# Moving the second projection item of each attention step behind the weighted sums, and adding two identity products at the head of each alignment block

### What does this kernel compute?

```python
def nw_value(theta, A):                # the alignment; its gradient by theta is what is wanted
    def step(carry, d):                # one anti-diagonal
        ...
        v = jax.nn.logsumexp(jnp.stack([diag, up, left]), axis=0)
        new = jnp.where(valid, th + v, NEG)
...
aln = jax.vmap(jax.grad(nw_value, argnums=0))(theta, A)

qkv = xn @ W_qkv.T                     # the attention; xn is a twice normalised input
...
ac = jnp.einsum('bhqd,bhkd->bhqk', qu, k)
bd = rel_shift(jnp.einsum('bhqd,khd->bhqk', qv, p))
attn = jax.nn.softmax((ac + bd) / jnp.sqrt(jnp.float32(DK)), axis=-1)
out = jnp.einsum('bhqk,bhkd->bqhd', attn, v).reshape(b, t, d)
return out @ W_out.T + b_out
```

### What does the change do?

In the alignment, `warm(k)` is put ahead of the sums of every block but the first: it waits for `s_ln` and multiplies the identity by four copies of itself, 512 columns, two times, into `psum[2]`; nothing reads the result. In the attention, `turn_sums` goes directly behind `turn_s`, and the second item (`queries`, the first `keys`, the second `values`) goes from between `turn_sums` and `scores` to the end of the step, behind `weighted`. ScalarE's copies of these items go to the next step, behind `copy_sums` and ahead of `exponentials`.

```diff
@@ TensorE, alignment
+                    def warm(k):
+
+                        pe.wait_ge(s_ln, k)
+                        for _ in range(2):
+                            pe.matmul(psum[2][:, 0:512], ident[:, :], view(ident[:, :], 0, [[0, 4], [1, 128]]), start=True, stop=True)
+
                     pe.wait_ge(s_ths, NCH)
                     turn(0, 0)
                     turn(0, 1)
                     for k in range(NBLK):
+                        if k:
+                            warm(k)
                         for q in range(4):
                             sums(k, q)
@@ TensorE, attention
                         for b in range(GB):
                             turn_s(g, b)
 
+                            if b:
+                                turn_sums(g, b - 1)
+                            elif earlier:
+                                turn_sums(g - 1, GB - 1)
+
                             if earlier and b == 0:
                                 project(g - 1, 0)
...
                             if b == 7:
                                 turn_o(g, 0)
 
-                            if b:
-                                turn_sums(g, b - 1)
-                            elif earlier:
-                                turn_sums(g - 1, GB - 1)
+                            if b + AHEAD < GB or more:
+                                scores(later(g, s, b + 2), later(g, s, b + AHEAD), g * (2 * PAIR * GB) + (2 * PAIR * (b + 1) + AT_START))
+                            elif b + 2 < GB:
+                                content_alone(later(g, s, b + 2), g * (2 * PAIR * GB) + (2 * PAIR * (GB - AHEAD) + PAIR * (b + 1 - (GB - AHEAD)) + AT_START))
+                            weighted(g, s, b)
 
                             if more and b == 1:
                                 queries(g + 1, 0)
...
                             if more and b == 6:
                                 values(g + 1, 1)
-
-                            if b + AHEAD < GB or more:
-                                scores(later(g, s, b + 2), later(g, s, b + AHEAD), g * (2 * PAIR * GB) + (2 * PAIR * (b + 1) + AT_START))
...
-                            weighted(g, s, b)
@@ ScalarE, attention
                                 copy_sums(g, b - 1)
                             elif earlier:
                                 copy_sums(g - 1, GB - 1)
+                            if more and b == 2:
+                                copy_q(g + 1, 1 - s, 0)
+                            if more and b == 4:
+                                copy_q(g + 1, 1 - s, 1)
+                            if more and b == 5:
+                                copy_k(g + 1, 1 - s, 0)
+                            if more and b == 7:
+                                copy_v(g + 1, 1 - s, 1)
                             exponentials(g, b)
...
-                            if more and b == 1:
-                                copy_q(g + 1, 1 - s, 0)
-                            if more and b == 3:
-                                copy_q(g + 1, 1 - s, 1)
-                            if more and b == 4:
-                                copy_k(g + 1, 1 - s, 0)
-                            if more and b == 6:
-                                copy_v(g + 1, 1 - s, 1)
                             if b + AHEAD < GB or more:
                                 copy_f(*later(g, s, b + AHEAD))
```

More of the change, by code:

```diff
@@ L971, in round_ @@
                                 values(g + 1, 1)
-                            if b + AHEAD < GB or more:
-                                scores(later(g, s, b + 2), later(g, s, b + AHEAD), g * (2 * PAIR * GB) + (2 * PAIR * (b + 1) + AT_START))
-                            elif b + 2 < GB:
-                                content_alone(later(g, s, b + 2), g * (2 * PAIR * GB) + (2 * PAIR * (GB - AHEAD) + PAIR * (b + 1 - (GB - AHEAD)) + AT_START))
-                            weighted(g, s, b)
                     rounds(pe, round_)
```

### What did one profiled run look like?

How to read it: one execution, slowest core, us unless ns; L and a number is a source line. 1 busy time by engine, 2 the same in 40 slices (tenths; PEclk the granted TensorE clock), 3 DMA queues, 4 the chain that set the end, 5 groups by cost and what they waited for, 6 DMA issues and landing times. The chain is left out here.

```text
span 1561.1 us, 23511 instructions
## 1 busy us (share of the span) xinstructions
PE 1126.5 (72%) x7917; PEld 649.1 (42%) x7917; DVE 1083.5 (69%) x2678; ACT 760.9 (49%) x1122; POOL 471.8 (30%) x304
## 2 busy tenths in 40 slices
PE   6775776500004888888888887878888599999998
PEld 2332333200001455555555555555556444444443
DVE  4888888899975487777777777777767255555552
ACT  5432233200003577667667766776775344444444
POOL 0000000000003355665556656655554111111110
PEclk9987888755555699999999999999999899999999
DMA  4112111034420777877778878777788423333331
GB/s 123 32 68 95 54 54 55 0 132 188 165 96 27 216 215 225 239 221 226 209 223 235 235 217 235 224 224 209 215 232 244 152 69 111 110 109 109 108 110 58
DMA packets 211080, 236.78 MB, mean 152 GB/s; under 512 B 13005, under 2 KB 194765, under 8 KB 209485
## 3 DMA queue, kind: packets, MB, share of 16 engines
q1 hardware_dynamic: 211021, 236.02, 49.2%
HBM read 126.36 MB, written 105.43 MB: 148 GB/s over the span
## 5 line engine op out<-in xcount | busy, mean ns | idle before, releaser
L744 POOL TENSOR_TENSOR S<-S,mx 128x1024 f32<-128x1024 f32 x128 | 242.7, 1896 | 311.0 <-DVE mx L1154 310.8
L1150 DVE TENSOR_TENSOR S<-bank,BD 128x1024 f32<-128x1024 f32 x128 | 156.6, 1224 | 137.8 <-PE bank L850 135.8
L850 PE MATMUL bank<-KTm,QU 32*128 32x256 f32 x1024 | 184.2, 433 | 21.0 <-PE bank L850 20.6
L850 PE MATMUL bank<-Pm,QV 32*128 32x256 f32 x1024 | 187.3, 439 | 2.9 <-DVE S L1150 1.3
L1027 ACT ACTIVATE FS<-bank 128x1024 f32<-128x1024 f32 x128 | 146.3, 1143 | 65.0 <-PE bank L850 63.7
L1154 DVE TENSOR_REDUCE mx<-S 128x8 f32<-128x1024 f32 x128 | 156.2, 1220 | 4.4
L1033 ACT ACTIVATE PT<-bank 128x1024 f32<-128x1024 f32 x128 | 131.1, 1024 | 47.9 <-PE bank L902 37.7
L902 PE MATMUL bank<-ident,S 128*128 128x128 f32 x1024 | 150.1, 293 | 5.0 <-POOL S L744 5.0
L1504 ACT ACTIVATE HG<-bank,c 128x512 f32<-128x512 f32 x128 | 87.9, 687 | 105.8 <-PE bank L1400 102.5
L719 POOL MEMSET mhalf<- 128x8 f32 x1 | 0.1, 105 | 456.6 <-POOLq L176 456.6
L786 PE MATMUL bank<-ident,trig 128*128 128x128 f32 x1 | 0.4, 447 | 184.7 <-ACT trig L1038 184.7
(11 more groups left out here) (185 smaller groups left out, 2293.3 us busy)
## 6 DMA issues: line engine op xcount, KB each, us to landing
f_dram<-FS SPq DMA_DIRECT2D x128, 516.0 KB, 4.2
BD<-f_dram SPq DMA_DIRECT2D x128, 512.0 KB, 5.1
kk_dram<-KK SPq DMA_DIRECT2D x6, 2056.0 KB, 6.3
KK<-kk_dram SPq DMA_DIRECT2D x6, 2056.0 KB, 9.2
h_dram<-late SPq DMA_DIRECT2D x16, 512.0 KB, 3.6
Hx<-h_dram SPq DMA_DIRECT2D x16, 512.0 KB, 6.1
Hr<-h_dram SPq DMA_DIRECT2D x16, 512.0 KB, 6.5
h_dram<-Hr SPq DMA_DIRECT2D x16, 512.0 KB, 6.3
```

The lines of the kernel that those rows point to most:

```text
L744: pool.tensor_tensor(S[b % 4][:, :, :], S[b % 4][:, :, :], mx[:, b % 4, :].unsqueeze(2).to_broadcast([128, HEADS, N]), ALU.subtract).then_ ...
L850: return pe.matmul(bank[:, 2 * r * N:2 * (r + 1) * N], left[rows, :], right[rows, :, :], start=True, stop=True)
L1150: v.tensor_tensor(S[b % 4][:, :, :].rearrange("p (a z) k -> p a z k", z=2), psum[1][:, :].rearrange("p (a z k) -> p a z k", a=HEADS // 2, ...
```

### How long did it take before?

| what | before |
|---|---|
| time, median of 3 | 1566.34 us |
| the profiled execution, its own time | 1563.03 us |
| its span | 1561.1 us |
| TensorE matmul (PE) busy | 1126.5 us, 72% |
| VectorE (DVE) busy | 1083.5 us, 69% |
| ScalarE (ACT) busy | 760.9 us, 49% |
| GpSimd (POOL) busy | 471.8 us, 30% |
| from 40 to 290 us (forward alignment): PE, DVE busy; granted TensorE clock | 176.85, 220.76 us of 250; 0.84 |
| from 600 to 1150 us (attention): PE, DVE, ACT, POOL busy; granted clock | 453.99, 405.24, 383.79, 324.24 us of 550; 0.97 |

### Faster or slower?

Run time went down by 4.7%.

The changed kernel takes 1491.63 us, the median of four runs (1491.37 to 1493.23), against 1565.51 us before (1564.04 to 1567.33, four runs). The ratio is 0.953 with a 95% interval of 0.9513 to 0.9546: 74 us faster.

A forecast was written before the change was run, and what follows sets the result against it. The prediction took PE to set the attention's pace, made to wait by its order. 51 + 14 - 17 - 15 = 33 us there and 7 in the alignment gave 1566 - 33 - 7 = 1526 us, 1505 to 1551 us 8 times in 10.

The forecast's parts named there:

- The waits of the second items would go, 51 us: Attention, PE: waits for queries 29.5, first keys 14.2 and second values 7.4 us all go, 51 us together.
- A third of the 41.3 us of waits for the division would go, 14 us: Attention, twice a group: an item inside the interval and earlier turn_sums remove a third of the division waits, 14 us.
- VectorE's and GpSimd's chain around step 3 would take part of it back, 15 us: Attention, steps 3 and 4: DVE stands still for POOL's power, 3.11 us a group, losing some 15 us again.
- ACT's copies ahead of the exponentials would cost 17 us: Attention: the next first item waits for the copies, about 0.4 us three times a group, 17 us back.
- The feared case, ACT setting the pace: Attention: each second item costs 1 us more than it frees, 60 times; warming does nothing; near 1572 us; slower 0.05.
- The identity products would bring 7 of 11 us: Alignment: an earlier high clock removes DVE's waits for exponentials, about 1.6 us a block, 11 over seven blocks; 7 taken.

### Why the direction was right and the gain was forecast too small

The main cause of the 74 us is the new order in the attention: with that part alone the kernel is 56 us faster (ratio 0.9645), with the identity products of the alignment alone 13 us faster (0.9924). The forecast had 33 and 7 us for the two. Three of its steps failed: the waits for the division and the chain that brings new ones, together put at nothing and worth 21 us; the clock in the attention, left out and worth 9 us, which also hid 9 us of the waits that were read; and the gain in the alignment, taken at 7 us and measured at 13. "Undisturbed" is said below of a group of eight steps in which TensorE's clock never falls; such a group went from 43.77 to 40.24 us.

**The waits of the second items would go, 51 us: right.** Before, the queries, the first keys and the second values of a step waited for a copy or an addition of another engine that their own first item had started. Behind the scores and the weighted sums that source is long done. The waits of 29.5, 14.2 and 7.4 us are gone from the trace. Without the low clock that came with the old order they would have been about 60 us: so much they were in a kernel in which a product without use kept the clock up. But they were not worth the same everywhere. With only the items of steps 1 and 6 moved, 48 of the 56 us are there; with the items of steps 3 and 4 moved too, whose waits were 29 us, only 8 us more, because 10 us come back as a wait for the division in step 4 and 8 us as waits for ACT's copies.

**A third of the 41.3 us of waits for the division would go, 14 us: too low, a step that failed.** In an undisturbed group TensorE waited for the division twice, 1.34 us in step 2 and 1.59 in step 7. After the change the first is gone and the second is 0.71, since a second item now runs between the weighted sums of the step before and these. Over some fourteen groups that is 31 us and not 14. That the sums are transposed earlier, the second reason given, does little: that move alone took 6 us off these waits and left the time unchanged (ratio 1.0009), because it also uncovered the wait between the two items of step 6.

**VectorE's and GpSimd's chain around step 3 would take part of it back, 15 us: the mechanism right.** From step 3 on VectorE stands still for GpSimd's power, then scales, adds the scores, takes the maximum, adds the residual and divides, and TensorE's weighted sums of step 4 wait for that division. The chain is there; in the trace after the change it stands as follows (start, length, idle before), with VectorE idle for 3.27 us and then TensorE for 0.72:

```profile
815.40 1.12 DVE L1143 TENSOR_SCALAR Y<-Hx,mv,rs 128x128 f32<-128x128 f32 x4 [3.27 <-POOL rs L734]
...
820.09 0.64 PE L920 MATMUL bank<-PT,Vb 128*32 128x128 f32 x16 [0.72 <-DVE On L1169]
```

This wait in step 4 is new and makes 10 us. It is why the trace shows 41.3 us of waits for the division going down to 20 and not to 10. Steps 3 to 5 of an undisturbed group fell only from 17.00 to 16.76 us, though 2.57 us of waits of the second items went from them. Division and chain together were forecast at 14 - 15 = -1 us; they measured 31 - 10 = 21 us.

**ACT's copies ahead of the exponentials would cost 17 us: right in size, in part by luck.** The three copies cost less than was forecast, about 0.3 us each and not 0.4, 12.0 us in all; a new wait of 6.2 us for ACT's copy of the sums, which was not foreseen, makes it 18. The feared case, ACT setting the pace, did not come: it is busy 330 us of 430 in the attention after the change.

**The clock in the attention was left out, 9 us: a step that failed.** The forecast took PE's pace as that of the high clock and gave the clock's mean of 0.97 no term. Before the change TensorE had ten stretches of 3.4 us at 1.2 GHz. Each began within 0.5 us of the end of a wait for the division of 1.3 to 1.6 us. The view by stretches of the kernel before, around one of them (length, busy time of PE, PEld, DVE, ACT and POOL, granted clock, DMA share, GB/s):

```profile
739.80:743.20 3.40, 1.64 (x23) 0.77 (x25) 3.29 (x19) 2.15 (x3) 2.52 (x2) 1.00 0.96 289
743.20:746.60 3.40, 3.40 (x28) 3.02 (x25) 2.14 (x2) 0.87 (x2) 2.37 (x3) 0.50 0.89 246
746.60:750.00 3.40, 3.23 (x45) 2.14 (x44) 1.97 (x4) 2.99 (x6) 0.75 (x1) 1.00 0.84 246
```

The step that starts in the second of these took 5.47 us in place of 4.23. One product without use, put into these gaps of the kernel before, removed all ten and made it 9 us faster (ratio 0.9942), though it left the length of an undisturbed group at 43.7 us. The change shortens these waits to at most 0.7 us, and all but one of the low stretches are gone. The Trainium skill, "TensorE: Matmul & The Clock Gate", section "A second HAM failure mode: psum-queue depth-cycling", tells of a kernel whose TensorE pauses briefly between groups of products often enough that its clock swings between the two levels; these traces agree, with waits of no more than 1.6 us.

**A term that no one had: TensorE is busy for longer, some 11 us.** The same undisturbed group, before and after (busy time of PE, PEld, DVE, ACT and POOL, granted clock, DMA share, GB/s):

```profile
966.78:1010.55 43.77, 35.32 (x394) 23.27 (x392) 32.87 (x80) 30.95 (x46) 25.86 (x17) 1.00 0.78 228
```

```profile
916.78:957.02 40.24, 36.12 (x394) 23.55 (x393) 32.51 (x80) 30.82 (x46) 25.84 (x17) 1.00 0.85 249
```

For the same 394 instructions at the same clock TensorE is busy 0.8 us longer, an estimated 11 us over fourteen groups. Why is not shown.

The sum for the attention is then 60 + 31 - 10 - 18 - 11 + 9 = 61 us, where the trace has 58 and the runs of that part alone have 56. Some of its terms are read from one group and taken times fourteen, so the 3 to 5 us left are within its roughness.

**The identity products would bring 7 of 11 us: mechanism right, size too small, the third step that failed.** They gain 13 us over seven blocks. They keep TensorE busy for 3.8 us between the logarithm and the first sums, and the clock is up after at most one product of the sums instead of three; DVE's waits for the exponentials, 1.8 us in most blocks, all but vanish. The forecast's 1.6 us a block was a mean over six blocks, of which the first two had shorter waits, and it took 7 of the 11 us in case the clock did not come up in part of the blocks; it came up in all seven. The same products 16 columns wide gained nothing (ratio 1.0005), so it is the time TensorE is busy and not the early wait or the loaded weights. The Trainium skill, "TensorE: Matmul & The Clock Gate", says in "Part 1: The HAM clock gate" that the slow clock is the default state and that activity releases it, which is what both runs show.

The two parts measured alone make 67 to 69 us and the whole change 74; that difference is only in part explained.

### What carries over to other kernels?

When an engine in program order waits for something that its own instruction two places earlier set off, put the independent work of the step between the two, even if the result is then copied a step later: here that took 56 us off, the clock's share included, most of it from two steps in eight. For each wait that goes, ask which wait stands behind it: 29 us of waits were worth 8, and 18 came back under other names. Read waits from a part of the trace at the full clock, since a slow stretch hides some of them (51 us were read where 60 were to be had). Look at the granted clock in short stretches also where its mean is near 1: a product without use in a gap of TensorE is a cheap test of whether the gaps cost clock.

### What was not expected of the hardware?

Before the change TensorE's granted clock dropped from 2.4 to 1.2 GHz for 3.4 us ten times in the attention, though TensorE never waited longer than 1.6 us there. In a group of 44 us it waits five times for 1.1 to 1.6 us. Each drop came within 0.5 us of the end of one of 28 waits for the division of 1.3 to 1.6 us, seven times in step 2 and three times in step 7. The length of a wait alone does not decide it. With the early transposition alone 28 such waits of 1.2 to 1.6 us were left and the clock never dropped; with a product in them they were at most 0.5 us, the first keys' waits of up to 1.5 us stayed, and it never dropped either. What decides which wait is followed by a drop is not shown.

A low stretch cost 1.2 us where it fell into step 0, and 0.2 to 0.7 us a group where it fell into steps 2 and 3: there step 3 grew from 6.03 to 6.91 us, but the next shrank from 6.77 to about 6.0, because its wait for VectorE's residual shrank from 1.44 to 0.66.
